# A ViT tower with a sparse expert layer: expert tiles taken two at a time, the first of them started while the image pipeline drains

### What does this kernel compute?

```python
logits = xf @ Wr + br                                # 12544 x 64
topk_logits, topk_idx = top_k(logits, 2)
gates = softmax(topk_logits, axis=1)
combine = zeros((T, E)).at[arange(T)[:, None], topk_idx].add(gates)
for e in range(64):
    h = relu(xf @ W1[e] + b1[e])                     # 64 -> 128
    y = h @ W2[e] + b2[e]                            # 128 -> 64
    out = out + combine[:, e:e + 1] * y
```

### What was edited?

Two tiles become one slot: rows, weights, transposes, matmuls, relu and evictions work on a buffer of two tiles (256 columns), with 4 buffers of two where there were 8 of one; the results' indirect DMAs stay one to a tile. After 29 of the 32 pairs a first table is made, of 112 tiles that hold only rows which are already certain: for each expert its whole tiles so far. Of these 56 slots, 32 are interleaved with the pipeline's last steps, one slot to a step, from step 5 of round 32 on, in every engine's program. The other 24 follow behind the pipeline; among them the counts of all pairs are taken, a second table is made of what is left (152 tiles), and the 64 fills are issued among the slots' loads, half on SyncE's queue and half on ScalarE's. The weights of a slot are issued one slot ahead, where they were issued six tiles ahead. The matmul results use one bank, where two took turns.

The diff, cut to its core (VectorE's making of the tables, which is the same arithmetic in two phases, is left out):

```diff
     TILE = 128
     CAP = (T // TILE + 2) * TILE
-    NB2 = 8
-    NTILE = -(-(2 * T // TILE + X1 - 1) // NB2) * NB2
+    GS = 4
+    NTILE = -(-(2 * T // TILE + X1 - 1) // (2 * GS)) * 2 * GS
+    NSLOT = NTILE // 2
+    EARLY = NPAIR - 3
+    NFULL = (EARLY * 4 * L - X1 * (TILE - 1)) // TILE // (2 * GS) * 2 * GS
+    NTAB = max(NFULL, NTILE - NFULL)
     ROW = E + 2
     FAR = 2.0 ** 20
...
+            def row_starts(g):
+                alone(sp)
+                _, at = nc.values_load_multi_w_load_instructions(metai[0:1, 0, bass.ds(g * 2 * GS, 2 * GS)], engines=[mybir.EngineType.SP],
+...
+                return at
+            def load_slot(g, i, at, reuse):
+                if reuse:
+                    sp.wait_ge(xT_sb, (g - 1) * GS + i + 1)
+                    alone(sp)
+                for c in range(2):
+                    sp.dma_start(xr[i][:, c, :], rows_d[bass.ds(at[2 * i + c], TILE)]).then_inc(x_tile[i], 16)
+            sp.wait_ge(meta_done, 1)
+            sp.wait_ge(rows_out, 16 * 8 * EARLY)
+            sp.dma_start(rows_d[X1 * CAP:X1 * CAP + TILE], tail[:]).then_inc(fill_out, 16)
+            at = row_starts(0)
+            for i in range(GS):
+                load_slot(0, i, at, False)
+            at = row_starts(1)
+            for i in range(GS):
+                load_slot(1, i, at, True)
+            spread_gates(NPAIR - 1)
+            FILLS = NDRAIN // GS + 1
+            with sp.Fori(2, FILLS) as g:
+                at = row_starts(g)
+                for i in range(GS):
+                    load_slot(g, i, at, True)
             sp.wait_ge(fill_known, 1)
-            sp.dma_start(rows_d[X1 * CAP:X1 * CAP + TILE], tail[:]).then_inc(fill_out, 16)
-            fill(sp, 0)
+            with sp.Fori(FILLS, FILLS + 4) as g:
+                at = row_starts(g)
+                ends = region_ends(sp, g * 8 - FILLS * 8, 8)
+                for i in range(GS):
+                    load_slot(g, i, at, True)
+                    for c in range(2):
+                        sp.dma_start(rows_d[bass.ds(ends[2 * i + c], TILE)], tail[:]).then_inc(fill_out, 16)
+            with sp.Fori(FILLS + 4, NFULL // (2 * GS)) as g:
+                at = row_starts(g)
+                for i in range(GS):
+                    load_slot(g, i, at, True)
...
+            sp.wait_ge(meta_done, 2)
+            with sp.Fori(NFULL // (2 * GS), NSLOT // GS) as g:
+                at = row_starts(g)
+                for i in range(GS):
+                    load_slot(g, i, at, True)
...
+            def send(s, i):
+                pool.wait_ge(yo_done, s + 1)
+                alone(pool)
+                for c in range(2):
+                    pool.indirect_dma_start(out=y_d, out_offset=bass.IndirectOffsetOnAxis(ap=dst[i][:, c:c + 1], axis=0),
+                                            in_=yo[i][:, c, :], in_offset=None, bounds_check=2 * T - 1, oob_is_err=False).then_inc(y_out[i], 16)
+            def slot(s, i):
+                if not (isinstance(s, int) and s < 2):
+                    send(s - 2, (i - 2) % GS)
             def count_in(n):
                 pool.wait_ge(chosen_done, n + 1)
+                if isinstance(n, int) and n >= EARLY:
+                    pool.wait_ge(cnt_mm, 1)
                 pool.wait_ge(rank_mm, n + 1)
                 pool.tensor_tensor(seen[:], seen[:], chosen[:], ALU.add).then_inc(seen_done, 1)
...
+                    if SUB * r + k in SLOT_AT:
+                        s = SLOT_AT.index(SUB * r + k)
+                        slot(s, s % GS)
...
+            for s in range(NDRAIN, NFULL // 2):
+                slot(s, s % GS)
+            with pool.Fori(NFULL // (2 * GS), NSLOT // GS) as g:
+                for i in range(GS):
+                    slot(g * GS + i, i)
+            for s in range(NSLOT - 2, NSLOT):
+                send(s, s % GS)
...
+            def table(part, phase):
+                X, Y = (ps_s, ps_b)[phase]
+                lo, hi = ((0, NFULL), (NFULL, NTILE))[phase]
+                if part == 0:
+                    pe.wait_ge(seen_done, (EARLY, NPAIR)[phase])
+                    if phase == 0:
+                        pe.wait_ge(e1_done, SUB * NPAIR)
+                    else:
+                        pe.wait_ge(rows_done, NPAIR)
+                        for c in range(4):
+                            mm(Y[0:1, 0:X1], ones16[0:LB, 0:1], seen[:, c, :], start=c == 0, stop=c == 3)
+                    for c in range(4):
+                        end = mm(X[0:X1, 0:1], seen[:, c, :], ones16[0:LB, 0:1], start=c == 0, stop=c == 3)
+                    end.then_inc(cnt_mm, 1)
+                if part == 1:
+                    pe.wait_ge(cum_in, phase + 1)
+                    mm(X[0:X1, 0:1], upto[:], ntl[:], start=True, stop=True).then_inc(cum_mm, 1)
+                if part == 2:
+                    pe.wait_ge(past_in, phase + 1)
+                    mm(X[0:1, 0:hi - lo], place_of[:], here[:, 0:hi - lo], start=True, stop=False)
+                    mm(X[0:1, 0:hi - lo], beyond[:], past[:, 0:hi - lo], start=False, stop=True)
+                    mm(Y[0:1, 0:hi - lo], onesf[0:X1, 0:1], past[:, 0:hi - lo], start=True, stop=True).then_inc(meta_mm, 1)
...
+            ZB = [ps_u, ps_t]
+            def x_slot(s, i):
+                pe.wait_ge(x_tile[i], (s - i) * (32 // GS) + 32)
+                if not (isinstance(s, int) and s < 2):
+                    pe.wait_ge(xT_sb, s - 1)
+                alone(pe)
+                for c in range(2):
+                    end = pe.transpose(ps_s[i % 2][0:E, TILE * c:TILE * c + TILE], xr[i][:, c, 0:E], ident[:])
+                end.then_inc(xT_mm, 1)
+            def z_slot(s, i):
+                pe.wait_ge(w_tile[i], (s - i) * (32 // GS) + 32)
+                pe.wait_ge(xT_sb, s + 1)
+                if isinstance(s, int) and s < 2:
+                    pe.wait_ge(u_lo, HEADS * NPAIR)
+                    pe.wait_ge(t_evac, SUB * NPAIR)
+                else:
+                    pe.wait_ge(hT_sb, s - 1)
+                for c in range(2):
+                    end = mm(ZB[i % 2][:, TILE * c:TILE * c + TILE], wt[i][:, c, 0:HID], xT[i % 2][:, TILE * c:TILE * c + TILE], start=True, stop=True)
+                end.then_inc(zt_mm, 1)
+            def y_slot(s, i):
+                pe.wait_ge(hT_sb, s + 1)
+                if isinstance(s, int) and s < 1:
+                    pe.wait_ge(hb_ready, NPAIR)
+                else:
+                    pe.wait_ge(yo_done, s)
+                for c in range(2):
+                    o = ps_o[:, E * c:E * c + E]
+                    mm(o, hT[i % 2][:, TILE * c:TILE * c + TILE], wt[i][:, c, HID:HID + E], start=True, stop=False)
+                    end = mm(o, b2_row[:], wt[i][:, c, 0:E], start=False, stop=True)
+                end.then_inc(yt_mm, 1)
+            def slot(s, i):
+                x_slot(s, i)
+                if not (isinstance(s, int) and s < 1):
+                    z_slot(s - 1, (i - 1) % GS)
+                if not (isinstance(s, int) and s < 2):
+                    y_slot(s - 2, (i - 2) % GS)
...
+                    if 0 <= SUB * r + k - TABLE_AT < 3:
+                        table(SUB * r + k - TABLE_AT, 0)
+                    if SUB * r + k in SLOT_AT:
+                        s = SLOT_AT.index(SUB * r + k)
+                        slot(s, s % GS)
             rounds(pe, round_)
+            for s in range(NDRAIN, NFULL // 2):
+                if s < NDRAIN + 3:
+                    table(s - NDRAIN, 1)
+                slot(s, s % GS)
+            with pe.Fori(NFULL // (2 * GS), NSLOT // GS) as g:
+                for i in range(GS):
+                    slot(g * GS + i, i)
+            z_slot(NSLOT - 1, GS - 1)
+            y_slot(NSLOT - 2, GS - 2)
+            y_slot(NSLOT - 1, GS - 1)
...
+            def h_slot(s, i):
+                act.wait_ge(zt_mm, s + 1)
+                if not (isinstance(s, int) and s < 2):
+                    act.wait_ge(yt_mm, s - 1)
+                act.activation(hT[i % 2][:], ZB[i % 2][:, 0:2 * TILE], ACT.Relu).then_inc(hT_sb, 1)
...
+            def weights(i, ex):
+                alone(act)
+                for c in range(2):
+                    act.dma_start(wt[i][:, c, :], E1W[bass.ds(ex[c], 1)].rearrange("o d h -> (o d) h")).then_inc(w_tile[i], 16)
+            ahead = [None]
+            def slot(s, i):
+                if s == 0:
+                    act.wait_ge(meta_done, 1)
+                    weights(0, experts(0, 2))
+                if s == NFULL // 2 - GS:
+                    act.wait_ge(meta_done, 2)
+                if i == 0:
+                    ahead[0] = experts(2 * s + 2, 2 * GS)
+                if s >= 1:
+                    h_slot(s - 1, (i - 1) % GS)
+                weights((i + 1) % GS, ahead[0][2 * i:2 * i + 2])
...
+            for g in range(FILLS, FILLS + 4):
+                ends = region_ends(act, X1 // 2 + (g - FILLS) * 8, 8)
+                for i in range(GS):
```

(235 more changed lines are left out.)

21 lines of the change are left out of this document (2 added, 19 removed).

### What does the profiler show before the change?

The page is one execution under the profiler, slowest core; times in us unless marked ns, Lnnn a source line. Parts: engine busy times, 40 slices in busy tenths (PEclk is TensorE's granted clock), DMA queues, the critical chain, the costliest instruction groups (busy, mean ns, idle before and its releaser), DMA issues.

```text
span 2341.3 us, 57032 instructions
## 1 busy us (share of the span) xinstructions
PE 1851.1 (79%) x15478; PEld 1343.3 (57%) x15478; DVE 1630.8 (70%) x5038; ACT 1494.6 (64%) x6061; POOL 1123.0 (48%) x1611
## 2 busy tenths in 40 slices
PE   2678888888888888888888888888888735887780
PEld 2345556666665655555565666666666425776670
DVE  1366887888888878778787877888888533444443
ACT  0588787888887877777787877778888311222220
POOL 2323444455554444444444444444544334777771
PEclk9799998999999999999999989999998857879895
DMA  7844444455555544455444444444410137545446
GB/s 101 96 69 70 73 73 73 73 81 84 86 78 75 78 74 73 76 82 90 74 73 73 73 73 73 73 73 73 74 33 35 61 27 118 128 125 128 123 105 165
DMA packets 240081, 192.33 MB, mean 82 GB/s; under 512 B 89151, under 2 KB 220368, under 8 KB 239840
## 3 DMA queue, kind: packets, MB, share of 16 engines
q1 hardware_dynamic: 180576, 149.24, 40.7%
q10 hardware_dynamic: 42624, 27.05, 4.9%
q0 software_dynamic: 16640, 13.13, 2.5%
HBM read 170.41 MB, written 21.08 MB: 82 GB/s over the span
## 4 chain that ended last, share of the span: by engine, by line
PE 29%; DVE 23%; DMA 15%; ACT 15%; issue 11%; ACTq 3%; SPq 3%; POOL 1%; DVEq 0%; POOLq 0%
DMA gate_scratch<-combT 5%; DMA gates_b<-gate_scratch 5%; ACT e L989 5%; DVE p L1224 4%; DVE nmax L1206 3%; ACT p L999 3%; PE ps_o L724 3%; PE ps_b L911 3%; DVE us L1202 2%; DVE hid L1297 2%; ACTq L1112 2%; ACT us L940 2%; DVE xh_c L1261 2%; DMA y_scratch<-yo,dst 2%; PE ps_t L710 2%
## 5 line engine op out<-in xcount | busy, mean ns | idle before, releaser
L496 POOL TENSOR_SCALAR_AFFINE_SELECT e<-e 98x196 f32<-98x196 f32 x512 | 198.9, 389 | 686.3 <-ACT e L989 682.7
L989 ACT ACTIVATE e<-ps_s,nmax 98x196 f32<-98x196 f32 x1024 | 438.4, 452 | 91.2 <-DVE nmax L1206 90.9
L999 ACT ACTIVATE p<-e,rins 98x98 f32<-98x98 f32 (+1 forms) x1024 | 436.1, 454 | 1.6 <-POOL e L496 1.6
L1206 DVE TENSOR_REDUCE nmax<-ps_s 98x2 f32<-98x392 f32 x512 | 287.1, 561 | 167.2 <-PE ps_s L701 163.9
L504 POOL DMA_INDIRECT rows_scratch<-rows,posi x256 | 257.0, 1004 | 107.2 <-issue 101.1
L940 ACT ACTIVATE pt<-ps_t 98x294 f32<-98x294 f32 x512 | 229.5, 448 | 122.2 <-PE ps_t L710 117.4
L1224 DVE TENSOR_TENSOR p<-p,rins 98x294 f32<-98x294 f32 x512 | 302.9, 592 | 5.7
L582 POOL DMA_INDIRECT y_scratch<-yo,dst x264 | 256.6, 972 | 103.1 <-issue 66.5
L700 PE MATMUL ps_s<-xh_a,us 128*98 128x196 f16 x1024 | 232.0, 264 | 67.5 <-DVE us L1202 67.3
L1105 ACT ACTIVATE hT<-ps_b 128x128 f32<-128x128 f32 x264 | 73.1, 277 | 298.1 <-PE ps_b L911 204.7
L710 PE MATMUL ps_t<-ident,p 98*98 98x98 f32 x1536 | 244.3, 271 | 6.4 <-ACT pt L940 3.3
(11 more groups left out here) (254 smaller groups left out, 4793.1 us busy)
## 6 DMA issues: line engine op xcount, KB each, us to landing
gates_b<-gate_scratch SPq DMA_DIRECT2D x128, 392.0 KB, 5.4
xin<-in_x SPq DMA_DIRECT2D x192, 196.0 KB
xin<-in_x SPq DMA_DIRECT2D x192, 189.0 KB
wt<-in_E1W ACTq DMA_DIRECT2D x264, 96.0 KB
xr<-rows_scratch SPq DMA_DIRECT2D x264, 33.0 KB
raw<-y_scratch SPq DMA_DIRECT2D x32, 196.0 KB
y_scratch<-yo,dst POOLq DMA_INDIRECT x264
rows_scratch<-rows,posi POOLq DMA_INDIRECT x256
```

Of the source, the lines that this page charges most:

```text
L989: last = act.activation(e1[k % NA][:, b, :], ps_s[k % 2][0:LB, L * b:L * b + L], ACT.Exp, bias=nmax[k % NA][:, b:b + 1], accum_out=sums[k ...
L999: last = act.activation(p2[k % NA][:, LB * b:LB * b + LB * (b + 1)], e1[k % NA][:, b, 0:LB * (b + 1)], ACT.Exp, scale=rins[k % NA][:, 0, b ...
L1206: dve.tensor_reduce(nmax[k % NA][:], ps_s[k % 2][0:LB, 0:2 * L].rearrange("p (b m) -> p b m", b=2), AX, ALU.max, negate=True).then_inc(max ...
```

### How long did it take before?

| what | before |
|---|---|
| time, median of 3 | 2338.7 us |
| profiled execution: its own time, its span | 2343.11 us, 2341.3 us |
| mean granted TensorE clock, share of full speed | 0.895 |
| busy PE, DVE, ACT, POOL, share of the span | 79%, 70%, 64%, 48% |
| expert tiles, indirect DMAs of their results | 264, 264 |

### What was predicted before the run?

GpSimd's indirect DMAs, 1.27 us a tile, were taken as the limit after the drain. From 1841 us on, 382 us plus 22 us of waits gives 404 against 446; 2338.7 less 42 is about 2297 us, range 2266 to 2330.

### What happened to the run time?

Change in run time: -1.5%.

The changed kernel takes 2299.39 us (median of four runs, 2292.27 to 2304.7) where the kernel before takes 2334.62 us (median of four). The ratio is 0.9847, with a 95% interval of 0.9805 to 0.9888: a gain of 35 us, with an interval of 26 to 46 us.

What follows compares the result with a forecast made beforehand.

Steps and rivals of the forecast that it cites:

- GpSimd sets the pace of the tiles: After the first tile: 118 indirect DMAs in 150 us, 1.27 us a tile, 335 us for 264; double tiles gain nothing.
- GpSimd's own sum, 382 us: From 1841 us on, after the change: 335 us of tiles, 39 us of row scatters, some 8 us of small operations.
- 22 us of waits it cannot avoid: Estimated allowance for drain steps queued behind slot work, a start-up of a few microseconds, and fills sharing DMA engines with loads.
- 446 us before: Kernel before, from 1841 us on: 111 us to the first tile and 335 us of tiles.
- Two sources, the drain's idle time and the gap of table and fills: Idle GpSimd time gained: 64 tiles start in the drain, and table and fill no longer stand alone.
- each of its steps would queue behind slot work: In the drain, the chain queues behind each engine's slot work at every step; part of the 22 us allowed.
- The way to no gain: From 1841 us on: 481 us against 446 us, about 2374 us; slower by over 0.5% had chance 0.08.
- The first of its terms: In the drain, slot work and steps add up instead of overlapping: 73 us of chain plus 82 us of 64 tiles.

### Why was the prediction right?

The forecast was 2297 us in a range of 2266 to 2330; the kernel takes 2299.4, a ratio of 0.9847. The main cause of the gain is idle time of GpSimd that is now used: 61 of the 264 result DMAs are issued by 1975 us, by when the kernel before had issued 15, and the tiles behind that point go no faster than before. That the forecast came within 2.4 us is partly luck. It took 42 us off 2338.7 us; beside the changed kernel the one before took 2334.6 us, and the gain was 35 us, with an interval of 26 to 46 us.

- *GpSimd sets the pace of the tiles, so that making two tiles at once buys nothing.* Right. With the double tiles alone (no slot in the drain, tables and fills ahead of the first slot) the kernel took 2345.1 us, a ratio of 1.0015 to the kernel before. Behind the drain the changed kernel issues 119 result DMAs in 150 us, the kernel before 118. With ScalarE's reads of expert numbers taken out the pace stayed at 1.27 us a tile; with half of the DMAs taken out a slot of two tiles went from 2.52 to 2.41 us. This matters because the chain of waits names another path there, through ScalarE's queue and the weights. That path is the runner-up, 4% behind, and with both relieved a slot took 1.82 us, at a higher TensorE clock.
- *GpSimd's own sum, 382 us, plus 22 us of waits it cannot avoid, against 446 us before.* Right: from the begin of the last pair's stage B to the last result DMA the changed kernel takes 406.5 us, where the sum gave 404, and the one before 450.9. The 22 us were an allowance; it came to 24.5 us (406.5 less 382). Most of them show in the trace: up to 1962 us GpSimd was idle 16.3 us until a result of VectorE came, and 6.8 us ahead of its first small operation; among the fills, from 1975 to 2050 us, it was idle 7 us more than the usual 0.3 us between two DMAs. The row scatters took back some of it, with 9 us of idle time ahead of them where the sum had 15.
- *Two sources, the drain's idle time and the gap of table and fills.* Right, and now priced. With the slots all behind the drain the kernel took 2326.6 us (ratio 0.9939): hiding table and fills is worth 0.6%, about 14 us, and the drain's overlap the other 0.9%, about 21 us. In the profiled stretches it is 18 and 26 us. Neither part is what it looks like in the profile of before: the gap was 36 us and the drain 73.
- *Why less than that:* the drain itself grew from 73 to 128 us. The forecast said that each of its steps would queue behind slot work, and the trace has TensorE waiting up to 10.8 us for a small GpSimd operation that stood behind result DMAs. But GpSimd is only a part of it: with half of the result DMAs left out TensorE waited 5 us for GpSimd there instead of 21, and the drain still took 110 us. TensorE was busy 97 of the 128 us, where it had been busy 41 of 73. These 56 us of slot work are as much as the drain grew; that TensorE's work and no other engine's makes the rest of the growth, no run shows. In those 128 us 59 result DMAs were issued, which at 1.27 us are 75 us of GpSimd's time, for 55 us of growth: about 20 us gained. The other 6 us are start-up: with the slots behind the drain the first result came 16 us behind the last pair's row numbers, and only some 10 of them went to row scatters that either kernel has to do.
- *The way to no gain (slot work and steps add up, fills still cost their time, weights come late).* The first of its terms came true by two thirds (55 us of 82). Second table and fills cost about 7 us of pace instead of 36, and weights issued one slot ahead did not slow the tiles behind the drain. What that short lead costs ahead of them is not shown. What ScalarE's reads of expert numbers cost there is: without them the stretch from stage B's begin to the last result DMA was 12 us shorter in the profiled execution, 6 us in the drain and 6 with the fills, and the kernel took 2287.7 us, a ratio of 0.9804 whose interval overlaps the changed kernel's.

### What carries over to other kernels?

Before overlapping two phases, add up the work of the engine that sets the pace of the one that is moved, here GpSimd's DMAs, over both; that sum plus its waits gives the new length. The doubling, which spares the other engines instructions, gave nothing here. Expect the phase that is overlapped to grow: what one gains is the work moved in less the growth of the chain that it is moved into, here 75 less 55 us, and that growth can be as large as the work that comes onto another engine, here 56 us on TensorE. And where the chain of waits and an engine without gaps name different limits, both may be within a few per cent: relieve each alone, and both together, before building on either.

### What did the runs show of the hardware?

An indirect DMA of 128 rows of 256 bytes keeps GpSimd busy 0.972 us, and the next follows 0.305 us behind when no data is waited for, whether there is one semaphore wait to each or one to two. The busy time is the issue, not the transfer: the last one starts at 2240.5 us and is busy until 2241.5, and the chain follows it 2.11 us from its start to its landing. The Trainium skill ("Perfetto Trace Analysis", section "DMA Instruction — SWDGE (GPSIMD)") says the same, that the profiled end is that of descriptor generation and not of the data's movement; this trace agrees, with a landing 1.1 us behind that end.

ScalarE's queue takes 1.78 us to read eight expert numbers from SBUF into registers, 0.22 us each. The Trainium skill ("Runtime: NRT & Kernel Launch", section "Instruction fetch mechanics") gives about 0.2 us a register for loads that it describes as coming from HBM; this trace has nearly the same for SBUF.

The forecast does not speak of TensorE's granted clock. In the tiles behind the drain it was 0.90 of full speed before the change, with TensorE busy 117 us of 150, and 0.83 after, busy 126 us of 150; the pace, which GpSimd sets, did not move. With half of the result DMAs left out it was 0.82, between its two levels of 1.2 and 2.4 GHz, with TensorE busy 120 us of 140. With ScalarE's reads of expert numbers left out as well it was 1.00, busy 112 of 120, and the slots, at 1.82 us, came below the 2.13 us that had been worked out from TensorE's busy time at the lower clock.
